# Spare matmuls on TensorE in three of its waits, in a four-layer graph network

## The diff under test

Matmuls whose results nobody reads are added to TensorE's program in four places: 12 transposes before the first layer, 18 matmuls of 128x128 by 128x512 (in `F32R`) between the two linear layers of layer 1, 14 after the second, and 16 between the second group of transposes `c_tr(1)` and `x_tr(0)`. They write PSUM banks that hold nothing at that time.

```diff
             pe.wait_ge(ident_ok, 1)
+            for _ in range(12):
+                nc.tensor.transpose(psO[:, 0:P], ident[:], ident[:])
             for_batches(pe, B, att_pe(pe, 0, A0))
+
+            def keep_running(bank, count):
+                for _ in range(count):
+                    nc.tensor.matmul(bank, AT[:, 0, HN:HN + P], AT[:, 1, HN:N], start=True, stop=True)
+
             pe.wait_ge(consts_in, 16 * NCONST)
...
             nc.tensor.matmul(psO[:, 0:2], w3t[:], acol[:], start=True, stop=True).then_inc(wa_ps, 1)
 
+            keep_running(psS[1][:, 0:HN], 18)
+
             def l1b(k):
...
+            keep_running(psT[0][:], 14)
             c_tr(0)
             for b in range(4):
                 c_tr(b + 1)
+                if b == 0:
+                    keep_running(psS[1][:, 0:HN], 16)
                 x_tr(b)
                 h_mm(b)
```

## The computation

```python
# x: (8, 1024, 128), adj: (1024, 1024), h = 256, f32
def _L1_gnn_ref(features, A, W1, b1, g1, be1, W2, b2, g2, be2):
    ...
    agg = jnp.einsum('nm,bmd->bnd', A_hat, features)
    x = agg.reshape(-1, d)
    h = jax.nn.relu(_batchnorm(x @ W1.T + b1, g1, be1))
    out = h @ W2.T + b2
    out = _batchnorm(out, g2, be2)
    return out.reshape(b, n, -1)
...
x = _layernorm(x + _L0_gnn_ref(x, adj, L0_gnn_W, L0_gnn_b_lin, L0_gnn_b), axis=-1)
x = _layernorm(x + _L1_gnn_ref(x, adj, L1_gnn_W1, ...), axis=-1)
x = _layernorm(x + _L2_gnn_ref(x, L2_gnn_W, adj, L2_gnn_bias), axis=-1)
x = _layernorm(x + _L3_gnn_ref(x, adj, L3_gnn_W, L3_gnn_a), axis=-1)
```

## Where the time went without the edit

| what | value |
|---|---|
| time, median of 3 runs | 833.87 us (833.19 to 835.13) |
| time of the profiled execution | 833.68 us |
| its span in the trace | 831.9 us |
| mean granted TensorE clock | 0.971 |
| TensorE matmuls busy | 747.3 us (90% of the span) |
| VectorE busy | 622.3 us (75%) |
| ScalarE busy | 547.1 us (66%) |
| GpSimd busy | 257.2 us (31%) |

### Profiler output for the unedited kernel

The page is one execution under the profiler, slowest core; times in us unless marked ns, Lnnn a source line. Parts: engine busy times, 40 slices in busy tenths (PEclk is TensorE's granted clock), DMA queues, the critical chain, the costliest instruction groups (busy, mean ns, idle before and its releaser), DMA issues.

```text
span 831.9 us, 12623 instructions
## 1 busy us (share of the span) xinstructions
PE 747.3 (90%) x3370; PEld 507.7 (61%) x3370; DVE 622.3 (75%) x1630; ACT 547.1 (66%) x1147; POOL 257.2 (31%) x385
## 2 busy tenths in 40 slices
PE   5899999999999999997958899996798898889874
PEld 2666666766666658885425577585665565556542
DVE  2777787877769865776778786538798898898973
ACT  6977686776867765665818724712786786777661
POOL 0110000000000000002015622824567767867761
PEclk9999999999999999998978999999799999999998
DMA  8431011020000000000000000100001011100000
GB/s 311 179 126 51 2 51 32 18 76 0 0 0 0 1 1 0 0 1 0 0 0 1 1 0 1 51 26 0 2 25 52 27 38 38 50 13 13 25 26 25
DMA packets 22967, 26.35 MB, mean 32 GB/s; under 512 B 1168, under 2 KB 18832, under 8 KB 22928
## 3 DMA queue, kind: packets, MB, share of 16 engines
q1 hardware_dynamic: 22928, 25.90, 9.2%
HBM read 17.50 MB, written 4.19 MB: 26 GB/s over the span
## 4 chain that ended last, share of the span: by engine, by line
PE 23%; DVE 20%; issue 10%; ACT 5%; POOL 5%; DVEq 0%; POOLq 0%; ACTq 0%
PE psS L892 7%; PE psS L975 5%; DVE arena L578 4%; DVE arena L584 4%; PE psS L921 4%; DVE arena L609 2%; ACT H L1077 2%; PE psO L329 2%; DVE stats L615 2%; POOL arena L864 1%; POOL small L846 1%; POOL arena L854 1%; ACT arena L1079 1%; PE psT L902 1%; POOL negmax L851 1%
## 5 line engine op out<-in xcount | busy, mean ns | idle before, releaser
L329 PE MATMUL psO<-arena 128*128 128x512 f32 x512 | 240.9, 597 | 0.8 <-ACT arena L506 0.8
L495 ACT COPY arena<-psT 128x512 f32<-128x512 f32 x256 | 137.9, 591 | 88.2 <-PE psT L310 87.4
L465 ACT ACTIVATE arena<-arena,negmax 128x1024 f32<-128x1024 f32 x128 | 148.6, 1161 | 44.5 <-POOL negmax L851 37.9
L310 PE MATMUL psT<-ident,arena 128*128 128x128 f32 x1024 | 137.4, 278 | 36.8 <-ACT arena L465 26.0
L310 PEld LDWEIGHTS psT<-ident,arena 128*128 128x128 f32 x1024 | 117.1, 142 | 69.7 <-issue 43.1
L329 PEld LDWEIGHTS psO<-arena 128*128 128x128 f32 x512 | 88.6, 191 | 68.7 <-issue 68.6
L584 DVE SCALAR_TENSOR_TENSOR arena<-arena 128x1024 f32<-128x1024 f32 x64 | 89.3, 1395 | 10.9 <-POOL arena L854 10.9
L773 POOL TENSOR_SCALAR negmax<-rowmax 128x1 f32<-128x1 f32 x64 | 12.4, 194 | 266.1 <-DVE rowmax L570 266.1
L564 DVE SCALAR_TENSOR_TENSOR arena<-psS,G 128x1024 f32<-128x1024 f32 x64 | 77.8, 1216 | 20.4 <-PE psS L277 19.7
L854 POOL TENSOR_SCALAR arena<-arena 128x1024 f32<-128x1024 f32 x64 | 79.1, 1238 | 40.2 <-DVE small L578 40.2
L570 DVE CUSTOM_DVE_ANT_0 arena<-psS,arena 128x1024 f32<-128x1024 f32 x64 | 78.4, 1224 | 11.2 <-DVE arena L564 8.6
(11 more groups left out here) (160 smaller groups left out, 1125.4 us busy)
## 6 DMA issues: line engine op xcount, KB each, us to landing
arena<-xt_dram SPq DMA_DIRECT2D x8, 512.0 KB, 3.6
X<-adj_dram SPq DMA_DIRECT2D x4, 1024.0 KB, 10.3
X<-adjt_dram SPq DMA_DIRECT2D x4, 1024.0 KB, 10.8
X<-x_dram SPq DMA_DIRECT2D x8, 512.0 KB, 4.1
arena<-X SPq DMA_DIRECT2D x8, 512.0 KB, 2.9
out_dram<-arena SPq DMA_DIRECT2D x16, 256.0 KB, 2.3
wl2S<-wl_dram SPq DMA_DIRECT2D x1, 192.0 KB, 9.1
w1tS<-w1t_dram SPq DMA_DIRECT2D x1, 128.0 KB, 11.0
```

What stands on the lines that cost most here:

```text
L310: tr = nc.tensor.transpose(psT[half][:, m * P:(m + 1) * P], T[:, tile % 4, blk * P:(blk + 1) * P], ident[:])
L329: mm = nc.tensor.matmul(psO[:], hN[:, q, m, 0:C], PT[:, hq, m, :], start=(m == 0), stop=(m == NT - 1))
L465: nc.scalar.activation(T[:, r % 4, :], T[:, r % 4, :], ACT.Exp, bias=negmax[:, i:i + 1], scale=-1.0 if L == 3 else 1.0, accum_out=sums[:, ...
L495: nc.scalar.copy(PT[:, hq, half * HT:(half + 1) * HT, j * P:(j + 1) * P], v4(psT[half][:])).then_inc(A["pt_done"], 1)
```

## Timing with the edit

The kernel with the change takes 830.21 us (median of 5 runs, 829.79 to 832.79) against 834.19 us beside it (5 runs). The span of the profiled execution is 828.1 us against 831.9 us, and the mean granted TensorE clock 0.984 against 0.971.

The account below looks back on a forecast made before the run. It took TensorE's lower clock after each batch normalisation, on the chain that ended last, as the loss: 2.4, 1.6 and 1.3 us sum to 5.3 us, most of it passed on, giving 829.0 us, range 826.5 to 832.5.

Parts of the forecast that it names:

- The second linear layer: Second linear layer: its 64 matmuls, TensorE's alone for 30.16 us, lose half of 4.9 us at clock 0.50: 2.4 us.
- What a wait does to the clock: After each batch normalisation: TensorE stands still for 5.81 and 5.68 us, then works at a granted clock of 0.50.
- After the second normalisation: Stage after the second batch normalisation: 1.6 us from two transpose groups and 1.3 us from six matmuls behind them.
- two groups of eight transposes: On the chain after the second normalisation: eight transposes take 1.97 us at low clock, 1.16 at full; two groups, 1.6 us.
- the first products of layer 2: Six matmuls of 3.56 us would halve, but VectorE's statistics and ScalarE's evictions end soon after: 1.3 us of 1.8.
- the price of the sixteen spares: Ahead of the second transposes: about 0.23 us each, 3.7 us together, ending about when the work is ready.
- The way to slower: Second normalisation: clock falls nevertheless, sixteen spares take 7.4 us and hold up the transposes by about 3.5 us: 835.0 us.
- The start: First wait for loads: no clock loss, as the page has 9 in all early slices; nothing to win, twelve transposes fit.

## Afterwards

### Why the prediction was right, and where it was not

The main cause: the spare matmuls keep TensorE's clock up, or bring it back sooner, where TensorE alone sets the pace after a batch normalisation: the 64 matmuls of the second linear layer take 27.75 us instead of 30.16 us, and the stage after the second normalisation is 1.80 us shorter. The kernel became faster by 0.43% on the means (medians 834.19 and 830.21 us; 829.0 us had been forecast, with a range of 826.5 to 832.5 us). The figures of stages below come from eight traces: the kernels before and after, the 12 transposes alone, the 18 spares alone, the 14 with the 16, the 14 alone, the change without the 12, and the whole change again.

- **The second linear layer, right.** The forecast was that its 64 matmuls lose 2.4 us to a granted clock of 0.50 at their start. With the spares they run at 1.00 throughout and take 27.75 instead of 30.16 us, 2.41 us less. The 18 spares alone made the kernel faster by 0.35% (831.63 against 834.63 us), and all four traces with the 18 have this stage at 37.3 us, the four without at 39.2 to 39.7 us.
- **What a wait does to the clock, right.** The Trainium skill, "TensorE: Matmul & The Clock Gate", section "What's actually happening", says of the clock that "the default state is throttled, and activity releases the throttle". The traces agree: at the first normalisation the granted clock fell to 0.50 in a wait of 5.81 us, and with 18 spares in that wait, which left 1.60 us idle, it stayed at 1.00.
- **After the second normalisation, the mechanism right and the size too large.** Forecast were 1.6 us from two groups of eight transposes and 1.3 us from the first products of layer 2, together 2.9 us; measured were 1.80 us in one trace of the whole change and 1.15 us in another. The step that failed was the price of the sixteen spares: at 0.23 us each they are 3.7 us and were to end about when the data are ready. The clock fell ahead of them in spite of the fourteen, they took 4.8 us, and the second transposes began 1.17 us after their rows were written. Up to those rows the stage gained 0.88 us (9.36 us before, 8.48 us after), as forecast for the first group (0.8). From there to batch 1's first normalised rows it gained 0.92 us (8.48 us before, 7.56 us after); with the 1.17 us of delay added back that is 2.09 us, as forecast for the second group and the products (0.8 + 1.3). In the other three traces with the sixteen, gain and delay add up to 2.09 or 2.10 us as well. The first 0.88 us are in only two of the four: in the other two the clock had fallen before the first transposes. The fourteen leave 2.47 us of the wait idle; whether more of them would hold the clock was not tried.
- **The way to slower came half true.** The forecast's condition for a slower kernel was that the clock falls at the second normalisation nevertheless, and the sixteen spares then hold up the work behind them by 3.5 us. The fall happened, but the clock rose again during the spares, so the delay was 1.2 us, and the products behind them ran at the upper clock. With the 14 spares alone the kernel is where it was before (ratio 0.9995, 0.9983 to 1.0008): the six products take 3.73 us there. With 14 and 16 it is 0.34% faster.
- **The start: the outcome right, the reason wrong.** The forecast said that there is no clock loss there, because the clock line shows 9. The durations say otherwise: two matmuls that take 1.02 us at 31 us take 2.05 us at 5 us in the kernel before. The transposes still gain nothing: alone they gave a ratio of 1.0002 (0.9988 to 1.0016), and the whole change is the same with and without them (829.72 and 829.7 us). They do not bring the clock up: the two matmuls behind them take 2.08 us, and by the durations the work at 17 to 18 us is the first at the upper clock in the three traces with them and in four of the five without (in the kernel before it is the work past 21 us). What follows waits for something else besides: ScalarE waits in that stretch 1.7 to 3.1 us for the load of the transposed adjacency in all eight traces, and the exponentials that TensorE's transposes wait for stand behind it in ScalarE's order: in the first trace of the change TensorE waited 3.3 us for them.
- **Not forecast: a gain of 1.07 us where nothing was edited**, at the change from layer 2 to layer 3. The stretch is 30.4 to 30.6 us in all four traces that have the 16 spares and 31.4 to 31.7 us in the four without. There TensorE stands still once more and works at 0.50 after it; why less long with the 16 is open. Without this gain the forecast would have been 2.3 us off instead of 1.2 us: it makes up for the 1.1 us by which the second normalisation fell short, so that the closeness of the total is in part luck.

The median of the first comparison is 4.0 us lower. The three gains in its traces add up to 5.3 us, and the 1.57 us by which the first normalisation came later belong to those two executions: in the eight traces it begins between 387.72 and 389.97 us, and the kernel before happened to have the earliest.

### What to carry to other kernels

Where TensorE sets the pace right after a wait in which its clock fell, the loss is half of the time that the trace shows at the lower clock on the chain of waits (here 4.9 us, and 2.4 us of loss), and spare matmuls that end before the wait does can win it back: here 18 of them at 0.23 us, in a wait of 5.8 us, won back all of it. Where they leave more of the wait idle (2.47 us here, and not 1.60 us), or short bursts of work break the wait up, the clock may fall all the same; price the spares at the lower clock, since they then stand in front of the work (4.8 us instead of 3.7 us here). Look at whether the spares do raise the clock for the work behind them: the 12 transposes at the start did not (2.08 us for the two matmuls behind them, 2.05 us without), and bought nothing.

### What the runs showed of the hardware that was not expected

**The clock row says 1.00 in the first microseconds, the durations do not.** Busy time by stretch at the start of the kernel after, and TensorE's instructions at the start and at 32 us in the same trace:

```profile
0.00:4.00 4.00, 2.54 (x12) 2.42 (x12) 0.00 (x0) 1.28 (x1) 0.75 (x8) 1.00 0.51 145
4.00:6.00 2.00, 1.14 (x3) 0.50 (x2) 0.46 (x3) 0.00 (x0) 0.00 (x0) 1.00 0.68 178
```

```profile
1.46 2.82 PE L875 MATMUL psO<-ident 128*128 128x128 f32 x12 [1.46 <-POOL ident L751]
...
5.14 2.08 PE L397 MATMUL psB<-arena,w 128*128 128x512 f32 x2 [0.86 <-DVE cols L1137]
...
32.44 1.02 PE L397 MATMUL psB<-arena,w 128*128 128x512 f32 x2
```

The same two matmuls take 2.08 us at 5 us and 1.02 us at 32 us: by these durations TensorE begins at the lower clock, right behind 2.8 us of transposes too, though the row says 1.00. In the kernel before, without the transposes, they take 2.05 us at 5 us. The durations of the same instruction at two places showed the clock here where the clock row did not.

**The same program meets the clock's falls at different points.** In one execution of the whole change the first transposes after the second normalisation ran at the upper clock (0.66 us for the first four), in the other at the lower one (1.12 us). In the kernels without spares at the first normalisation the same 64 matmuls took 30.16 us before, 29.57 us with the 12 transposes alone, 29.97 us with the 14 and 16 alone and 29.65 us with the 14 alone.

**A stage that was not edited became shorter.** At the change to layer 3 the granted clock is low while TensorE waits and then works. Three stretches of it, first with the 14 spares alone, then in the second trace of the whole change:

```profile
580.00:584.00 4.00, 0.00 (x0) 0.00 (x0) 3.20 (x4) 1.68 (x4) 3.58 (x5) 0.50 0.00 0
584.00:588.00 4.00, 0.76 (x4) 0.79 (x5) 2.89 (x10) 2.69 (x5) 1.01 (x2) 0.50 0.01 2
588.00:592.00 4.00, 4.00 (x21) 4.00 (x20) 2.63 (x5) 2.57 (x5) 1.04 (x1) 0.50 0.00 0
```

```profile
580.00:584.00 4.00, 0.67 (x4) 0.70 (x5) 2.98 (x10) 2.68 (x5) 1.00 (x2) 0.50 0.01 2
584.00:588.00 4.00, 4.00 (x25) 3.96 (x25) 2.54 (x4) 2.83 (x6) 1.04 (x1) 0.67 0.02 4
588.00:592.00 4.00, 3.49 (x29) 3.05 (x28) 4.00 (x11) 3.96 (x10) 3.84 (x6) 1.00 0.01 2
```

The last comes to this work 3.9 us earlier (its last residual sum starts at 572.34 us, the other's at 576.24 us). TensorE is busy throughout its stretch from 584 us, and a mean clock of 0.67 leaves 2.6 of these 4 us at 0.50; with the 14 alone the first such stretch, from 588 us, is at 0.50 from end to end. The shorter low stretch goes with the 16 spares in eight traces of eight; why the clock comes back sooner there was not tried and stays open.
